# Zero rows and zero columns around the low-rank products of a feed-forward stage

**Trace summary.** One profiled execution on the slowest core, in us unless ns is written; L12 is line 12 of the kernel. 1 busy time (PEld: TensorE's weight loads), 2 busy tenths in 40 slices (PEclk: granted clock), 3 DMA queues, 4 the chain that ended last, 5 costly groups with the idle time before them and its releaser, 6 DMA issues. The chain is left out here.

```text
span 2185.0 us, 28216 instructions
## 1 busy us (share of the span) xinstructions
PE 1682.9 (77%) x11077; PEld 1104.2 (51%) x11077; DVE 1489.1 (68%) x2323; ACT 829.4 (38%) x1410; POOL 533.3 (24%) x378
## 2 busy tenths in 40 slices
PE   2688877787787872753388988889889898899777
PEld 1233333333233321543177777777777777778522
DVE  3677678777867736321778888888888888887232
ACT  0154544445354560100244434444334444343222
POOL 4001100110010110474223333333333233332000
PEclk9799998999999995755699999999999999999877
DMA  2515202110310001454000000000000000000000
GB/s 84 126 40 161 44 15 77 29 22 15 82 41 19 1 1 33 106 121 99 5 5 11 11 11 10 6 11 11 11 11 6 11 11 11 6 1 1 4 19 19
DMA packets 91728, 71.41 MB, mean 33 GB/s; under 512 B 26545, under 2 KB 84274, under 8 KB 89298
## 3 DMA queue, kind: packets, MB, share of 16 engines
q1 hardware_dynamic: 85458, 64.43, 11.2%
q0 software_dynamic: 6144, 5.25, 1.6%
HBM read 45.17 MB, written 24.30 MB: 32 GB/s over the span
## 5 line engine op out<-in xcount | busy, mean ns | idle before, releaser
L527 ACT ACTIVATE probs<-psS 128x512 f32<-128x512 f32 (+3 forms) x768 | 346.2, 492 | 356.1 <-PE psS L442 351.4
L567 DVE TENSOR_REDUCE row_max<-psD 128x1 f32<-128x128 f32 (+7 forms) x512 | 367.6, 753 | 129.0 <-PE psD L362 123.4
L1054 POOL TENSOR_TENSOR feat<-feat,den 128x2048 f32<-128x2048 f32 x64 | 231.8, 3622 | 645.1 <-DVE den L1340 645.1
L361 PE MATMUL psD<-k_stack,q_stack 127*128 127x512 bf16 (+3 forms) x768 | 226.2, 352 | 95.3 <-DVE row_max L567 66.3
L333 POOL TENSOR_SCALAR_AFFINE_SELECT probs<-probs 128x512 f32<-128x512 f32 x128 | 85.1, 665 | 707.7 <-ACT probs L527 707.7
L442 PE MATMUL psS<-q_stack,k_stack 128*128 128x512 bf16 (+3 forms) x768 | 244.3, 344 | 13.5 <-ACT probs L527 10.8
L1184 PE MATMUL psD<-v,atT 128*128 128x128 f32 x1024 | 193.9, 281 | 49.6 <-DVEq L1332 46.8
L1184 PEld LDWEIGHTS psD<-v,atT 128*128 128x128 f32 x1024 | 154.6, 194 | 70.3 <-DVEq L1332 52.5
L1235 ACT ACTIVATE feat<-feat 128x2048 f32<-128x2048 f32 x64 | 122.4, 1913 | 147.2 <-DVEq L1333 146.9
L1187 PE MATMUL psD<-state,qfT 128*128 128x128 f32 x896 | 173.2, 275 | 0.0
L457 PE MATMUL psO<-probs,v_aug 128*32 128x512 f32 (+3 forms) x1536 | 170.7, 517 | 1.0 <-POOL probs L333 0.9
(11 more groups left out here) (193 smaller groups left out, 2771.1 us busy)
## 6 DMA issues: line engine op xcount, KB each, us to landing
q_stack<-q_parts SPq DMA_DIRECT2D x48, 192.0 KB
k_stack<-k_parts SPq DMA_DIRECT2D x48, 192.0 KB
y_sums<-xe SPq DMA_DIRECT2D x16, 512.0 KB, 5.9
rows<-y_sums SPq DMA_DIRECT2D x128, 64.0 KB, 1.9
q_parts<-parts SPq DMA_DIRECT2D x4, 768.0 KB, 3.7
k_parts<-parts SPq DMA_DIRECT2D x4, 768.0 KB, 3.5
x_rows<-xe SPq DMA_DIRECT2D x4, 768.0 KB, 4.0
wg<-in_L_ffn_w_gate SPq DMA_DIRECT2D x16, 192.0 KB, 2.6
```

Of the source, the lines that this page charges most:

```text
L361: nc.tensor.matmul(ps[:, k0:k1], q, k_stack[0:P - 1, hd, k0:k1], start=True, stop=k1 < w)
L527: nc.scalar.activation(probs[:, n % (LAG + 1), j, 0:w], psS[:, (S_.pos - 1) % 3, 0:w], ACT.Exp, scale=SCALE).then_inc(exp_done, 1)
L567: d_done(nc.vector.reduce_max(row_max[:, i:i + 1], ps[:, 0:(qt + 1) * P], AX))
L1054: nc.gpsimd.tensor_tensor(f, f, den[:, t % 2, s].unsqueeze(2).broadcast_to([P, 2 * H1, FD]), ALU.mult).then_inc(scaled, 1)
```

**Timings so far.**

| | before |
|---|---|
| time, median of 3 runs | 2186.36 us (2184.67 to 2186.76) |
| profiled execution, its own time | 2186.7 us |
| its span in the profile | 2185.0 us |
| TensorE busy (PE) | 1682.9 us, 77% |
| VectorE busy (DVE) | 1489.1 us, 68% |
| ScalarE busy (ACT) | 829.4 us, 38% |
| granted clock of TensorE, whole span | 0.9 |

**Reference program.**

```python
def _L1_ffn_ref(x, U1, V1, b1, U2, V2, b2):
    P = jnp.einsum('bsd,dr->bsr', x, U1)            # 128 -> 32
    H = jax.nn.gelu(jnp.einsum('bsr,rf->bsf', P, V1) + b1)   # 32 -> 512
    Q = jnp.einsum('bsf,fr->bsr', H, U2)            # 512 -> 32
    return jnp.einsum('bsr,rd->bsd', Q, V2) + b2    # 32 -> 128
...
x = x + _L1_ffn_ref(_layernorm(x, axis=-1), L1_ffn_U1, L1_ffn_V1, ...)
```

**Patch.** The weights `u1`, `v1w`, `u2`, `v2b` and the intermediate `pr` and `qr` get 128 partitions or 128 columns where they had 32 or 33. VectorE fills the weights with zeros at the start of the stage, the loads wait for that and then write the part that holds data; `qr` is filled with zeros outside its 32 data rows and its row of ones. The products then use all 128 rows and columns of the array: L1471 and L1482 write 128 rows of PSUM (96 of them zero), L1476 and L1488 contract over 128 rows. The number of matmuls and the columns that each streams are unchanged. VectorE copies 128 rows of `pr` instead of 32.

```diff
--- before.py
+++ after.py
@@ -1411,14 +1411,14 @@
             CH = 512
             CT = CH // P
             NC = S // CH
-            u1 = sb("u1", [P, RANK])
-            v1w = sb("v1w", [RANK, DFF])
-            u2 = sb("u2", [P, JF, RANK])
-            v2b = sb("v2b", [RANK + 1, D])
+            u1 = sb("u1", [P, P])
+            v1w = sb("v1w", [P, DFF])
+            u2 = sb("u2", [P, JF, P])
+            v2b = sb("v2b", [P, D])
             b1c = sb("b1c", [P, JF])
-            pr = sb("pr", [RANK, NC, CH])
+            pr = sb("pr", [P, NC, CH])
             hg = sb("hg", [P, NC, JF, CH])
-            qr = sb("qr", [RANK + 1, NC, CH])
+            qr = sb("qr", [P, NC, CH])
             ob = sb("ob", [P, NT, D])
             f_full, f_free, h_full, h_free = sem("f_full"), sem("f_free"), sem("h_full"), sem("h_free")
             f_in, f_setup, var4, sd4, ready4, step4 = (sem("f_in"), sem("f_setup"), sem("var4"), sem("sd4"), sem("ready4"),
@@ -1430,9 +1430,10 @@
             with nc.Block() as block:
                 @block.sync
                 def _(sp):
-                    sp.dma_start(u1[:], U1).then_inc(f_in, 16)
-                    sp.dma_start(v1w[:], V1).then_inc(f_in, 16)
-                    sp.dma_start(u2[:], U2.rearrange("(j p) r -> p j r", p=P)).then_inc(f_in, 16)
+                    sp.wait_ge(f_setup, 1)
+                    sp.dma_start(u1[:, 0:RANK], U1).then_inc(f_in, 16)
+                    sp.dma_start(v1w[0:RANK, :], V1).then_inc(f_in, 16)
+                    sp.dma_start(u2[:, :, 0:RANK], U2.rearrange("(j p) r -> p j r", p=P)).then_inc(f_in, 16)
                     sp.dma_start(v2b[0:RANK, :], V2).then_inc(f_in, 16)
                     sp.dma_start(v2b[RANK:RANK + 1, :], b2.rearrange("(o d) -> o d", o=1)).then_inc(f_in, 16)
                     sp.dma_start(b1c[:], b1.rearrange("(j p) -> p j", p=P), allow_slow_non_contiguous=True).then_inc(f_in, 16)
@@ -1455,7 +1456,7 @@
                         ins.then_inc(f_full, 1)
 
                     pe.wait_ge(f_in, 96)
-                    pe.wait_ge(f_setup, 1)
+                    pe.wait_ge(f_setup, 3)
                     with pe.Fori(0, B) as b:
                         F_.enter(b, F_PER)
                         H_.enter(b, H_PER)
@@ -1468,7 +1469,7 @@
                         for c in range(NC):
                             ps = f_take()
                             pe.wait_ge(f_free, F_.base + c + 1 + 2)
-                            f_give(nc.tensor.matmul(ps[0:RANK, 0:CH], u1[:], xnT[:, c * CH:(c + 1) * CH], start=True, stop=True))
+                            f_give(nc.tensor.matmul(ps[:, 0:CH], u1[:], xnT[:, c * CH:(c + 1) * CH], start=True, stop=True))
                         for c in range(NC):
                             pe.wait_ge(f_free, F_.base + NC + c + 1 + 2)
                             for j in range(JF):
@@ -1479,7 +1480,7 @@
                             ps = f_take()
                             pe.wait_ge(h_free, H_.base + (c + 1) * JF + 2)
                             for j in range(JF):
-                                last = nc.tensor.matmul(ps[0:RANK, 0:CH], u2[:, j, :], hg[:, c, j, :], start=j == 0, stop=j == JF - 1)
+                                last = nc.tensor.matmul(ps[:, 0:CH], u2[:, j, :], hg[:, c, j, :], start=j == 0, stop=j == JF - 1)
                             f_give(last)
                         for c in range(NC):
                             ps = f_take()
@@ -1518,6 +1519,13 @@
                         dve.wait_ge(f_full, F_.step())
                         return psD[:, (F_.n - 1) % 2, :]
 
+                    for zero in (u1[:], v1w[:], u2[:], v2b[:]):
+                        last = nc.vector.memset(zero, 0.0)
+                    last.then_inc(f_setup, 1)
+                    dve.wait_ge(f_setup, 1)
+                    nc.vector.memset(qr[RANK:RANK * 2, :, :], 0.0)
+                    nc.vector.memset(qr[RANK * 2:P, :, :], 0.0).then_inc(f_setup, 1)
+                    dve.wait_ge(f_setup, 2)
                     nc.vector.memset(qr[RANK:RANK + 1, :, :], 1.0).then_inc(f_setup, 1)
                     dve.sem_inc(f_free, 2)
                     with dve.Fori(0, B) as b:
@@ -1543,7 +1551,7 @@
                         for c in range(NC):
                             nc.vector.tensor_copy(xnT[:, c * CH:(c + 1) * CH], f_get()[:, 0:CH]).then_inc(f_free, 1)
                         for c in range(NC):
-                            nc.vector.tensor_copy(pr[:, c, :], f_get()[0:RANK, 0:CH]).then_inc(f_free, 1)
+                            nc.vector.tensor_copy(pr[:, c, :], f_get()[:, 0:CH]).then_inc(f_free, 1)
                         for c in range(NC):
                             nc.vector.tensor_copy(qr[0:RANK, c, :], f_get()[0:RANK, 0:CH]).then_inc(f_free, 1)
                         dve.wait_ge(ob_free, b + 1)
```

**Predicted.** TensorE was taken to carry the chain of waits in the last stage's four batches. Savings of 11.1 us (L1476) and 6.7 (L1482) against 2 lost at the start: 2186.4 - 17.8 + 2 = 2171 us, range 2165 to 2178.

**After the run.** New time over old: 0.9935, so faster.

The changed kernel takes 2168.87 us (median of 8 runs) against 2183.73 us of the kernel before (median of 8 runs beside it): a ratio of 0.9935, 95% interval 0.9919 to 0.9950. It is faster by about 0.65%, or 14.9 us by the medians. The profiled execution took 2169.39 us, its span is 2167.7 us.

A forecast was written before the change was run, and what follows sets the result against it.

The forecast's parts named there:

- The clock falls in the stream from 32 rows, and zero rows keep it up: Last stage, L1476 (v1w product): with zero rows it keeps full clock, four batches 30.5 us instead of 41.6, 11.1 saved.
- The u2 product gets the full clock handed on: Last stage, L1482: L1476 hands it the full clock, four batches 27.2 us instead of 33.9, 6.7 saved.
- The transposes and the first product stay at the low clock after the idle time between batches: Last stage, start of each batch: they follow some 6 us of idle TensorE and should stay low; no gain counted.
- The start loses about 2 us: Start of last stage: zero fills delay the loads about 1.6 us; qr fills lie mostly beside that wait; together 2 us lost.
- The sum: Whole kernel: 2186.4 us less 17.8 saved in L1476 and L1482, plus 2 lost at the start, gives 2171 us.
- a clock that follows the pauses between the v1w product and the gelu: Last stage, L1476 and its readers: pauses, not rows, set the clock; nothing rises, kernel ends slower at about 2189 us.

**Why the prediction was right, and where it was off by a little.**

The main cause is the granted clock of TensorE in one product. Before the change, the product with `v1w` streamed through 32 of the array's 128 rows; the granted clock fell from 1.00 to 0.50 in the middle of it, with TensorE busy for 4.20 of 4.20 us up to the fall and 7.19 of 7.20 after it (second batch), and the product with `u2` that follows had to begin at the low clock. With 96 zero rows under `v1w` and its data, and nothing else widened, the clock no longer fell in either product, and the kernel took 2167.70 us against 2186.21 of the kernel before, a ratio of 0.9915 (0.9895 to 0.9934). With everything of the change except those rows it took 2189.27 us, and nothing was gained. With the zero fills and the late loads alone it took 2187.73. In the profiles the last stage, from the last addition of the stage before on, lasted 121.8 and 122.0 us in the two kernels with 128 rows under `v1w`, and 137.2, 140.3 and 144.3 in the three with 32.

Three windows of the kernel before show the fall and the way back. The columns are: stretch, its length, TensorE's busy time and records, granted clock, DMA share, GB/s. The first is the second half of the v1w product, the second the beginning of the u2 product, the third the rest of it:

```profile
2097.80:2105.00 7.20, 7.19 (x10) 0.50 0.00 0
2105.00:2108.30 3.30, 3.30 (x6) 0.54 0.00 0
2108.30:2113.40 5.10, 5.10 (x13) 1.00 0.00 0
```

The share of busy time is full in all three; it doesn't tell them apart. What differs is the shape: 32 rows by 128 columns in the first, 128 rows by 32 columns in the others. The other batches show the same: over the second half of the v1w product the clock was 0.67, 0.50, 0.64 and 0.50 on average, and over the first 3.3 to 3.4 us of the u2 product 0.54 to 0.59. The levels are 1.2 and 2.4 GHz, the 0.50 and 1.00 of the profile.

Point by point:

- **The clock falls in the stream from 32 rows, and zero rows keep it up.** Right. In the chain the v1w product went from 41.6 to 30.5 us; the forecast had 41.6 to 30.5, from eight passes that took 3.81 us at the full clock. The Trainium skill (TensorE: Matmul & The Clock Gate, "Why this matters for your kernels") says that a single matmul from 32 rows takes the same time as one from 128. This case's trace agrees at equal clock: at 1.00, the first eight passes of the v1w product in a batch took 3.81 us from 32 rows before, and 3.79 and 3.81 from 128 rows in the first two batches after. What the 32 rows cost is not the pass but the clock of the passes that come after.
- **The u2 product gets the full clock handed on.** Right, at 27.5 us in the chain for a forecast of 27.2, from 33.9. Its 16 passes of a batch took 6.87 us where 6.8 had been worked out. Its own widening to 128 columns gave little or nothing: with 32 columns behind a widened v1w product it held 27.9 us of the chain, with 128 columns 27.5.
- **The transposes and the first product stay at the low clock after the idle time between batches.** Right in its price, only partly in the clock: the transposes ran at 0.50 in all four batches, but the clock rose within the product with `u1` in three of the four (0.50 to 0.78 on average over it). That product took 12.3 us in the chain after and 12.1 before. It varies from batch to batch, from 2.50 to 3.75 us after.
- **The start loses about 2 us.** It lost 1.80, and the step behind it was only roughly right. The forecast let the stage wait for the last of the late loads, with the fills of `qr` on VectorE beside it. The loads were indeed 1.5 us later (the last was issued 4.09 us after the last addition of the stage before, against 2.56). But ScalarE's square root waited for VectorE in the end, which had the fills and then the statistics to do: it came 0.22 us after ScalarE was ready. So the wait that ended last was the one for VectorE. The loads and the table load behind them came 1.58 us later than before; that alone would have cost about 1.58 us, and the work on VectorE made it 1.80.
- **The sum.** In the stage: 11.0 us from the v1w product and 6.4 from the u2 product, less 1.8 at the start and 0.2 in the first product, are 15.4, which is what the stage became shorter by. The forecast had 15.8. The medians differ by 14.9. The time itself came out 2.1 us below the forecast of 2171 although the gain was a little smaller than forecast: the forecast started from 2186.36 us for the kernel before, the median of three runs, and over eight runs that kernel took 2183.73.

The way in which it could have gone wrong, a clock that follows the pauses between the v1w product and the gelu, was not taken. These pauses are still there at full clock: the weight loads of the v1w product waited 12.5 us in all for ScalarE's gelu, before and after. Eight passes of the v1w product take 3.86 us and eight of the u2 product, whose weight loads wait for no other engine, 6.87 / 2 = 3.44; the clock held in both.

**What to carry to other kernels.**

Where TensorE is busy throughout and still runs at half clock, look at the shape of the product: here the one that contracted over 32 rows lost the clock, for itself and for the product behind it, and zero rows under both operands kept it up without one more pass. Padding that product alone was enough. Its 96 zero rows gave the whole gain, at a cost of 0.75 us at the start of the stage (9.72 us from the last addition to the first transpose, against 8.97), while the wider fills of all four cost 1.80. The stage as a whole came out no shorter for that, 122.0 us against 121.8.

**What was not expected of the hardware.**

- The added rows hold only zeros, in the weights and in the data, and still hold the clock at 1.00. So here it is the rows that the instruction uses, and not the values in them, that keep it up. The weight load and the stream were widened together, so which of the two counts is not shown.
- Columns don't act in that way: during a stream through 128 rows into 32 columns the clock rose to 1.00 in the kernel before (0.54 over its first 3.30 us, 1.00 over the rest), and it held 1.00 from the first pass of such a stream on when it began there.
- Whether 64 or 96 rows would be enough was not tried.
